# One kernel of six layers: mLSTM loop rebuilt around a kept transposed input, and top-2 routing rounds taken strictly in turn

### Which function is being tuned?

```python
# x is [32, 256, 128]
x = x + 0.5 * _L0_ffn_ref(_layernorm(x))          # expert choice, 8 experts
x = x + _L0_attn_ref(_layernorm(x))               # RWKV
x = x + 0.5 * _L0_ffn_ref(_layernorm(x))
x = x + 0.5 * _L1_ffn_ref(_layernorm(x))          # top 2 of 8 experts
x = x + _L1_attn_ref(_layernorm(x))               # mLSTM
x = x + 0.5 * _L1_ffn_ref(_layernorm(x))          # top 2 of 8 experts

def mlstm_parallel(q, k, v, ig, fg):              # 4 heads of 32
    lf_cum = jnp.cumsum(jax.nn.log_sigmoid(fg), axis=-1)
    log_D = jnp.where(causal, lf_cum[..., :, None] - lf_cum[..., None, :] + ig[..., None, :], neg_inf)
    m = jnp.max(log_D, axis=-1, keepdims=True)
    D = jnp.exp(log_D - m)
    C = jnp.einsum('bhid,bhjd->bhij', q, k) / jnp.sqrt(jnp.float32(DH)) * D
    n = jnp.maximum(jnp.abs(C.sum(axis=-1, keepdims=True)), jnp.exp(-m))
    return jnp.einsum('bhij,bhjd->bhid', C, v) / (n + BACKEND_EPS)

# then: normalized per head, times sigmoid(x @ Wo), @ Wdown
# _L1_ffn_ref: scores = x @ w_gate; the two best experts of each token, softmax of their two scores as gates
```

### What was edited?

The diff has two parts. (The expert loop's `name` fetches a block's four words with one register load in both kernels.)

In the mLSTM the transposed input of all 32 elements stays on chip from the first pass (`xT` grows from 2 to 32 elements), so that the second normalization, its transposes and the evictions of these are gone. Keys are stored once, and each head's scores contract over that head's own 32 rows. The decay weights are one exponential on ScalarE, over all 384 columns of each head; the causal mask is set on its result by two selects on GpSimd, where VectorE had added the bias and a mask ahead of the exponential. All engines' orders within a step change, the update of X comes one step later, the output gate has four buffers, and the loops are unrolled.

In the top-2 layers the order of `choose` and `page` becomes choose 0, page 0, choose 1, page 1 and so on, and TensorE and ScalarE place their parts (`rank`, `gate_exp`) to fit; normalizations of the next round's elements stand between `choose` and `page`.

```diff
     MIXED = P - (M1 - P)
     UP = 2 * M1
     WC = 2 * UP + 4 * C
-    EXP_AFTER = (RB + 1, 2 * RB + 5)
-    RANK_AFTER = (RB + 3, 3 * RB + 3)
+    EXP_AFTER = (RB, 2 * RB, 3 * RB)
+    RANK_AFTER = (RB - 1, 2 * RB - 1, 3 * RB - 1)
     CHUNKS = (0, P, 2 * M1 - P)
...
-    ORDER = (("choose", 0), ("page", 0), ("choose", 1), ("choose", 2), ("page", 1), ("choose", 3), ("page", 2), ("page", 3))
+    ORDER = tuple(itertools.product(range(ROUNDS), ("choose", "page")))
...
         ready = 0
-        for part, r in self.ORDER:
-            while part == "choose" and ready < min(B, self.RB * (r + 2)):
+        for r, part in self.ORDER:
+            while ready < min(B, self.RB * (r + 1 + (part == "page")) + 1):
                 norm(ready)
                 ready += 1
             (choose if part == "choose" else page)(r)
...
-        self.xT = f("xT", [P, 2, T])
+        self.xT = f("xT", [P, B, T])
...
-        self.ks = f("k", [P, 2, NH, T])
+        self.ks = f("k", [P, 2, T])
         self.vx = f("v", [P, 2, TP, NH, DH + 1])
-        self.th = f("o_tanh", [P, 2, TP, C])
+        self.th = f("o_tanh", [P, self.THR, TP, C])
...
-    def steps(self, eng, step):
-
-        pipeline(eng, step, 0, B + 1, 4, B - 3)
+    def steps(self, step):
+
+        for s in range(B + 4):
+            step(s, s % 2)
...
-        def turn(b, u):
-            pe.wait_ge(self.xa_done, b + 1)
-            need(pe, sh.x_done, self.x0 + b - 3)
+        def project_qk(b):
+            need(pe, self.qk_done, b)
+            pe.matmul(self.pq[:, 0:T], self.wq[:, :], self.xT[:, b, :], start=True, stop=True)
+            pe.matmul(self.pq[:, T:2 * T], self.wk[:, :], self.xT[:, b, :], start=True, stop=True).then_inc(self.qk_ready, 1)
+
+        def project_vo(b):
+            need(pe, self.vo_done, b)
             for t in range(TP):
-                i = pe.transpose(self.pm[:, t * P:(t + 1) * P], self.norm.xn[:, u, t, :], ident[:, :])
-            i.then_inc(self.yT_ready, 1)
-
-        def project_qk(b, u):
-            pe.wait_ge(self.yT_done, b + 1)
-            need(pe, self.qk_done, b)
-            pe.matmul(self.pq[:, 0:T], self.wq[:, :], self.xT[:, u, :], start=True, stop=True)
-            pe.matmul(self.pq[:, T:2 * T], self.wk[:, :], self.xT[:, u, :], start=True, stop=True).then_inc(self.qk_ready, 1)
-
-        def project_vo(b, u, t):
-            need(pe, self.vo_done, b)
-            i = pe.matmul(self.pvo[:, t * 2 * C:(t + 1) * 2 * C], self.xT[:, u, t * P:(t + 1) * P], self.wvo[:, :],
-                          start=True, stop=True)
-            if t == TP - 1:
-                i.then_inc(self.vo_ready, 1)
+                i = pe.matmul(self.pvo[:, t * 2 * C:(t + 1) * 2 * C], self.xT[:, b, t * P:(t + 1) * P], self.wvo[:, :],
+                              start=True, stop=True)
+            i.then_inc(self.vo_ready, 1)
 
         def scores(b, u):
             pe.wait_ge(self.qk_done, b + 1)
-            for h in range(NH):
-                need(pe, self.ct_done, NH * (b - 1) + h + 1)
-                pe.matmul(self.ps[h][:, 0:T], self.ks[:, u, h, 0:P], self.qs[:, u, :], start=True, stop=True)
-                pe.matmul(self.ps[h][:, T:T + P], self.ks[:, u, h, P:T], self.qs[:, u, P:T], start=True,
+            need(pe, self.ct_done, NH * b)
+            rows = [slice(DH * h, DH * h + DH) for h in range(NH)]
+            for h, k in enumerate(rows):
+                pe.matmul(self.ps[h][:, 0:T], self.ks[k, u, 0:P], self.qs[k, u, :], start=True, stop=True)
+            for h, k in enumerate(rows):
+                pe.matmul(self.ps[h][:, T:T + P], self.ks[k, u, P:T], self.qs[k, u, P:T], start=True,
                           stop=True).then_inc(self.s_done, 1)
...
-        def turn_back(b, u, newest):
+        def turn_back(b, u):
             pe.wait_ge(self.hg_done, b + 1)
-            need(pe, self.yT_done, newest)
             need(pe, sh.x_done, self.x0 + b)
...
         def step(s, u):
-            if inside(s + 1):
-                turn(s + 1, 1 - u)
             if inside(s):
                 scores(s, u)
+            if inside(s - 3):
+                out(s - 3, 1 - u)
+            if inside(s + 1):
+                project_qk(s + 1)
+                project_vo(s + 1)
+            if inside(s):
+                for h in range(NH):
+                    attend(s, u, h)
             if inside(s - 2):
-                turn_back(s - 2, u, s + 2 if inside(s + 1) else B)
-            if inside(s + 1):
-                project_qk(s + 1, 1 - u)
-            if inside(s - 2):
-                out(s - 2, u)
-            for h in range(NH):
-                if inside(s):
-                    attend(s, u, h)
-                if h < TP and inside(s + 1):
-                    project_vo(s + 1, 1 - u, h)
+                turn_back(s - 2, u)
 
         sh.start(pe, self.x0)
         pe.wait_ge(sh.consts, sh.N_CONSTS)
-        pe.wait_ge(self.setup, 2 + Rwkv.SETUP)
+        pe.wait_ge(self.setup, 1 + Rwkv.SETUP)
         turn_first(0, 0)
-        pipeline(pe, score, 0, B - 1, 2, B - 3)
+        for b in range(B):
+            score(b, b % 2)
         turn_gates()
         pe.wait_ge(self.cols_done, 1)
-        turn(0, 0)
-        project_qk(0, 0)
-        for t in range(TP):
-            project_vo(0, 0, t)
-        self.steps(pe, step)
+        project_qk(0)
+        project_vo(0)
+        self.steps(step)
 
     def scalar(self, act):
         def xT(b, u):
             act.wait_ge(self.xT_ready, b + 1)
-            need(act, self.scored, b - 1)
-            act.activation(self.xT[:, u, :], self.ps[u][:, 0:T], ACT.Copy).then_inc(self.xT_done, 1)
-
-        def x2T(b, u):
-            act.wait_ge(self.yT_ready, b + 1)
-            need(act, self.vo_ready, b - 1)
-            act.activation(self.xT[:, u, :], self.pm[:, 0:T], ACT.Copy).then_inc(self.yT_done, 1)
+            act.activation(self.xT[:, b, :], self.ps[u][:, 0:T], ACT.Copy).then_inc(self.xT_done, 1)
 
         def qk(b, u):
             act.wait_ge(self.qk_ready, b + 1)
             need(act, self.s_done, NH * (b - 1))
             act.activation(self.qs[:, u, :], self.pq[:, 0:T], ACT.Copy, scale=float(DH) ** -0.5)
-            for h in range(NH):
-                k = slice(DH * h, DH * h + DH)
-                i = act.activation(self.ks[k, u, h, :], self.pq[k, T:2 * T], ACT.Copy)
-            i.then_inc(self.qk_done, 1)
+            act.activation(self.ks[:, u, :], self.pq[:, T:2 * T], ACT.Copy).then_inc(self.qk_done, 1)
 
         def vo(b, u):
             act.wait_ge(self.vo_ready, b + 1)
             need(act, self.av_done, b - 1)
-            need(act, self.hg_done, b - 1)
+            need(act, self.hg_done, b - self.THR + 1)
             src = self.pvo[:, :].rearrange("p (t n) -> p t n", t=TP)
             act.activation(self.vx[:, u, :, :, 0:DH], src[:, :, 0:C].rearrange("p t (h d) -> p t h d", h=NH), ACT.Copy)
-            act.activation(self.th[:, u, :, :], src[:, :, C:2 * C], ACT.Tanh, scale=0.5).then_inc(self.vo_done, 1)
-
-        def decay_later(b, u):
+            act.activation(self.th[:, b % self.THR, :, :], src[:, :, C:2 * C], ACT.Tanh, scale=0.5).then_inc(self.vo_done, 1)
+
+        def decay(b, u):
 
             act.wait_ge(self.row_in[u], 8 * (b - u) + 16)
             need(act, self.ct_done, NH * (b - 1))
             for h in range(NH):
-                act.activation(self.logd[:, u, h, P:T], self.run_row[:, u, h, P:T], ACT.Exp,
-                               bias=self.aT[:, 0, bass.ds(NH * b + h, 1)])
-
-        def decay(b, u):
-
-            act.wait_ge(self.logd_done, b + 1)
-            d = self.logd[:, u, :, :].rearrange("p h (c n) -> p h c n", n=P)[:, :, 0:3:2, :]
-            act.activation(d, d, ACT.Exp).then_inc(self.d_done, 1)
+                n = NH * b + h
+                act.activation(self.logd[:, u, h, 0:T], self.run_row[:, u, h, :], ACT.Exp, bias=self.aT[:, 0, n:n + 1])
+                i = act.activation(self.logd[:, u, h, T:], self.run_row[:, u, h, P:T], ACT.Exp, bias=self.aT[:, 1, n:n + 1])
+            i.then_inc(self.d_done, 1)
 
...
         def step(s, u):
             if inside(s + 1):
-                x2T(s + 1, 1 - u)
-            if inside(s):
-                decay(s, u)
-            if inside(s - 2):
-                hT(s - 2, u)
+                qk(s + 1, 1 - u)
+                vo(s + 1, 1 - u)
             if inside(s - 1):
                 square(s - 1, 1 - u)
             if inside(s + 1):
-                decay_later(s + 1, 1 - u)
-            if inside(s + 1):
-                qk(s + 1, 1 - u)
-            if inside(s + 1):
-                vo(s + 1, 1 - u)
+                decay(s + 1, 1 - u)
             if inside(s):
                 avc(s, u)
+            if inside(s - 2):
+                hT(s - 2, u)
 
         self.sh.start(act, self.x0)
-        pipeline(act, xT, 0, B - 1, 2, B - 3)
+        for b in range(B):
+            xT(b, b % 2)
         act.wait_ge(self.gates, 1)
```

(89 more changed lines are left out.)

### What did one profiled run look like?

The page is one execution under the profiler, slowest core; times in us unless marked ns, Lnnn a source line. Parts: engine busy times, 40 slices in busy tenths (PEclk is TensorE's granted clock), DMA queues, the critical chain, the costliest instruction groups (busy, mean ns, idle before and its releaser), DMA issues.

```text
span 1989.7 us, 42086 instructions
## 1 busy us (share of the span) xinstructions
PE 1533.6 (77%) x10496; PEld 1430.5 (72%) x10496; DVE 1483.6 (75%) x4465; ACT 1027.4 (52%) x2548; POOL 1048.6 (53%) x1639
## 2 busy tenths in 40 slices
PE   6399999578756999978049995469899978069993
PEld 6299999466645999977049994358888867059993
DVE  6769898688876788888627776658878877447774
ACT  2388888222314888852126663136666642036662
POOL 3527786678852355443644445405666653644442
PEclk9999999798976999996569998559999975579997
DMA  4111010370001111002122223011111100122215
GB/s 169 33 34 37 29 35 9 94 168 0 0 1 49 33 33 34 25 5 107 40 61 67 63 54 88 7 35 64 53 53 63 53 22 23 49 62 67 63 44 170
DMA packets 95551, 104.31 MB, mean 52 GB/s; under 512 B 12328, under 2 KB 75965, under 8 KB 94880
## 3 DMA queue, kind: packets, MB, share of 16 engines
q1 hardware_dynamic: 85472, 85.09, 14.5%
q0 software_dynamic: 9920, 17.35, 2.6%
HBM read 67.94 MB, written 37.97 MB: 53 GB/s over the span
## 4 chain that ended last, share of the span: by engine, by line
PE 53%; DVE 25%; issue 10%; POOL 4%; ACT 2%; DMA 2%; DVEq 1%; SPq 1%; ACTq 0%; POOLq 0%
PE banks L542 5%; PE banks L531 3%; PE banks L522 3%; PE banks L1030 3%; PE banks L524 3%; PE banks L523 3%; PE banks L1043 3%; PE banks L1032 3%; PE banks L1031 3%; DVE rwkv_over L1533 3%; PE banks L1045 3%; PE banks L1044 3%; PE banks L1065 3%; DVE bnstats L241 3%; DVE mlstm_log_decay L1961 2%
## 5 line engine op out<-in xcount | busy, mean ns | idle before, releaser
L809 POOL DMA_INDIRECT rt_y<-top_y,top_xs x182 | 178.7, 982 | 230.0 <-DVE top_y L766 207.5
L1250 DVE TENSOR_TENSOR choice_hlo<-choice_h,choice_hhi 128x512 fp32r<-128x512 f32 x256 | 172.5, 715 | 49.1 <-ACT choice_hhi L1127 48.2
L802 POOL DMA_INDIRECT rt_rows<-top_payload,top_slot x128 | 130.6, 1020 | 110.8 <-DVE top_slot L722 73.6
L1119 ACT ACTIVATE choice_h<-banks 128x512 f32<-128x512 f32 x256 | 152.3, 600 | 61.8 <-PE banks L1032 48.7
L752 DVE SCALAR_TENSOR_TENSOR top_h<-top_silu,top_xs,banks 128x176 f32<-128x176 f32 x364 | 128.5, 394 | 41.4 <-ACT top_silu L596 40.4
L1030 PE MATMUL banks<-choice_xin_hi,ec_w_hi 128*128 128x256 f32 x512 | 146.7, 287 | 6.1 <-ACT choice_xin_lo L1112 4.7
L1043 PE MATMUL banks<-choice_hhi,ec_w_hi 128*128 128x256 f32 x512 | 145.7, 285 | 2.9 <-DVE choice_hlo L1250 2.9
L1127 ACT ACTIVATE choice_hhi<-choice_h 128x512 fp32r<-128x512 f32 x256 | 146.6, 625 | 0.0
L1032 PE MATMUL banks<-choice_xin_hi,ec_w_lo 128*128 128x256 f32 x512 | 144.8, 283 | 0.0
L1031 PE MATMUL banks<-choice_xin_lo,ec_w_hi 128*128 128x256 f32 x512 | 144.7, 283 | 0.0
L1045 PE MATMUL banks<-choice_hhi,ec_w_lo 128*128 128x256 f32 x512 | 143.3, 280 | 0.0
(11 more groups left out here) (303 smaller groups left out, 5676.7 us busy)
## 6 DMA issues: line engine op xcount, KB each, us to landing
choice_token_row<-choice_tokens SPq DMA_DIRECT2D x64, 256.0 KB, 3.1
mlstm_run_row<-mlstm_run SPq DMA_DIRECT2D x32, 512.0 KB, 3.6
rt_rows<-rt_blank SPq DMA_DIRECT2D x2, 6188.0 KB, 35.8
top_xs<-rt_rows SPq DMA_DIRECT2D x182, 68.0 KB, 1.8
top_y_in<-rt_y SPq DMA_DIRECT2D x16, 512.0 KB, 7.2
X<-in_x SPq DMA_DIRECT2D x8, 512.0 KB, 6.8
ec_stage<-in_ec_w SPq DMA_DIRECT2D x2, 2048.0 KB, 15.6
out_x<-X SPq DMA_DIRECT2D x8, 512.0 KB, 7.4
```

What stands on the lines that cost most here:

```text
L809: pool.indirect_dma_start(d.y[self.run], bass.IndirectOffsetOnAxis(ap=at, axis=0), self.y[:, u % self.YR, :], None, bounds_check=NT * P - ...
L1250: dve.tensor_tensor(flat(self.hlo), self.h[:, c, :], flat(self.hhi).bitcast(F32), ALU.subtract).then_inc(self.hlo_done, 1)
```

### What were the times without the change?

| | before |
|---|---|
| median of 3 runs | 1990.86 us (1990.62 to 1991.52) |
| time of the profiled execution | 1991.48 us |
| its span | 1989.7 us |
| TensorE matmuls busy | 1533.6 us (77%) |
| VectorE busy | 1483.6 us (75%) |
| ScalarE busy | 1027.4 us (52%) |
| GpSimd busy | 1048.6 us (53%) |
| chain that ended last, by engine | PE 53%, DVE 25%, issue 10%, POOL 4%, ACT 2%, DMA 2% |
| mean granted TensorE clock | 0.865 of full speed |

### Faster or slower?

The kernel now needs 2.8% less time.

| | before | after |
|---|---|---|
| median | 1991.19 us (1990.62 to 1991.95) | 1936.41 us (1931.78 to 1939.79) |
| profiled execution: span | 1989.7 us | 1930.0 us |
| mean granted TensorE clock | 0.865 | 0.859 |

The change makes the kernel faster: the ratio is 0.9723, with a 95% interval of 0.9701 to 0.9745, so 54.8 us by the medians where 77 were forecast. The time lies in the range. The two profiled executions differ by 59.7 us, since the profiled one of after was its fastest.

What follows compares the result with a forecast made beforehand. The prediction took TensorE's queue plus its waits on a round trip through ScalarE, VectorE and GpSimd to bound the mLSTM loop. Loop 54, start 3 and routing 20 made 77 us, so 1914 us, range 1880 to 1962.

Steps and rivals of the forecast that it cites:

- The bound before: mLSTM loop: TensorE's queue, 182.9 us of 200, plus its waits on a round trip through ScalarE, VectorE and GpSimd.
- loop term: mLSTM loop: 1.7 us less for each of 32 elements, 54 us in all.
- The 32-row scores: mLSTM loop: matmuls on separate 32-row strips run side by side, saving most of the scores, whose 256-column part took 57.8 us.
- The decay weights: mLSTM loop: VectorE loses the log decay, 2.5 us per element; ScalarE's exponentials grow by an estimated 0.7 us.
- The new bound and the clock: mLSTM loop after the change: ScalarE's loop bounds next, at about 7.5 us per element.
- the way to end slower: mLSTM loop: TensorE is granted the lower clock throughout, near 11.5 us an element, about 2040 us; slower given 0.05.
- The old round: mLSTM loop before the change: about 9.2 us per element, from 22 elements in 200 us.
- The sum: Whole kernel: 54 + 3 + 20 = 77 us gained, so 1914 us.
- Start of the loop: mLSTM start: dropping the second transposes and the key memset saves 3 us.
- Routing: Top-2 layers: in strict turn the scatters run through, first page some 2 us later; 9 to 12 us each, 20 in all.

### Why was the prediction right in direction and 22 us too high in the gain?

**The measured outcome and its main cause.** The kernel went from 1991.19 to 1936.41 us. In the traces about 40 us came from the mLSTM loop, where an element took 7.76 us instead of 9.05, and 16 us from the routing. The loop's main cause is that a round trip between two engines was opened. In the kernel before, VectorE worked through its queue of some 7.4 us per element, at whose end its output gate released ScalarE, which then evicted v, the gate and, last, the attention sums, and only these let VectorE begin the next element; VectorE waited 1.09 us there. Exchanging those evictions on ScalarE in the kernel before, and nothing else, gave 29 us (1963.24 beside 1992.49) and brought the loop from 9.05 to 8.10 us; unrolling the pass on top of it gave 6 us more.

The changed kernel opens the round trip by another means: the output gate has four buffers instead of two, so that the eviction of v and gate waits for the gate of four elements back. ScalarE's wait for the gate, 27.3 us in 160 before, is gone from its trace. That the buffers do this is read from the code and the trace; they weren't tried by themselves. VectorE still waits 1.4 us an element for the sums, which now stand behind eight exponentials, but its own queue is 5.8 us instead of 7.4. How the last 11 of the loop's 40 us divide among the unrolling, the kept input, the moved decay weights and the new orders isn't shown.

**The bound before.** The prediction read the bound as TensorE's queue, busy 91% of the loop, plus TensorE's waits on a round trip through the other engines, and so credited the gain to fewer scores and transposes and to the log decay. That step failed. Storing keys once and running the scores over 32 rows in the kernel before took 13 us of TensorE's work out of 160 and left the loop at 9.04 us; the kernel took 1987.54 us, 4.0 less, and by the traces at most 0.4 of that came from the loop. TensorE's share was high because its queue was nearly as long as the round trip; it didn't set it. The sums' wait behind the gate, worth the most of all that was tried, stands nowhere in the prediction's sum; that its loop term of 54 us came near the measured 40 is in part luck.

**The 32-row scores.** The forecast that the four heads' matmuls run side by side was right: the 256-column part takes 0.53 us instead of 1.73, 3.3 times less. The Trainium skill (TensorE: Matmul & The Clock Gate, Measured speedup vs the span model) gives 3.07 times for four row tiles at 512 columns, and this trace agrees roughly. Their worth was misread: with the scores over 128 rows again (of keys that aren't masked by head, so that the numbers are others) the changed kernel took 1939.01 us, only 2.6 us more.

**The decay weights.** The forecast took VectorE's 2.5 us per element as part of the gain, and let ScalarE's exponentials grow by 0.7 us; they grew by 1.2 (from 2.3 to 3.5 us an element). With VectorE adding bias and mask again, the changed kernel took 1934.39 us, no different. Once the round trip is open, the loop takes 8.03 us with TensorE's queue full (scores over 128 rows), 7.94 us with VectorE's fuller queue, and 7.76 in the changed kernel's fastest execution. These lie so close that undoing either part changes the median by less than 3 us.

**The new bound and the clock.** The prediction put the new round at 7.5 us and named ScalarE's loop (copies, square, exponentials, eviction, behind the first steps on the heads and the centring) as what bounds it. Where the granted clock is 1.00 this was right in part, and the round even shorter, 7.05 us. The chain that ended last in the changed kernel, from 1372.5 to 1386.5 us, runs through no matmul; a part of it (start, us):

```profile
1372.98 1.64 POOL mlstm_n L2022
...
1375.32 1.36 POOL mlstm_log_decay L2002 x2
...
1380.94 0.38 ACT mlstm_av L1820
...
1381.75 0.58 DVE mlstm_n L1944
```

It is a round over three engines, once in 14 us for two elements: some 5.3 us on GpSimd (per-head scales, selects, centring), 3.5 on ScalarE (the end of the square, exponentials, eviction of the sums) and 5.1 on VectorE. ScalarE is a part of it, and the forecast left out the selects and most of GpSimd's share. Where the clock is 0.81, for most of the middle of the loop (1428 to 1508 us and some us on either side), the chain passes through TensorE's matmuls too and an element takes 8.46 us. The term is mis-sized by this: its mean is 7.76 us. By an estimate from these figures, (7.76 - 7.05) x 31 = 22 us went there. The prediction had the lower clock only as the way to end slower. Doing the 256-column scores twice, about 0.4 us more work per element on the engine that was thought scarce, held the clock at 0.98 in that stretch and made the kernel 16.8 us faster (1919.65 us). So part of the expected gain was made on TensorE and given back by its clock. The Trainium skill (TensorE: Matmul & The Clock Gate, What's actually happening) says that the throttled state is the default and that activity releases it; this run agrees in direction.

**The old round.** 9.2 us was forecast for it and 9.05 measured, 5 us over the loop. It was a slip in the working: 22 elements in 200 us are 9.1 us each.

**The sum.** In the traces the loop gave 40.0 us of the 54 forecast, the start 2.0 of 3, the routings 15.7 of 20, and 2.0 more lie elsewhere: 59.7 of 77. The other 4.9 us of the shortfall are that the traced execution of the changed kernel was its fastest.

**Start of the loop.** 3 us were forecast for the dropped transposes and the memset. From the first block of the top-2 layer to the first attention eviction the traces differ by 2.0 us, with the first pass unchanged.

**Routing.** The mechanism was right, and 20 us were forecast. In the kernel before with the strict order alone the time fell by 16.3 us. The 64 scatters, which had waited for slots three times, wait once and span 80.7 us instead of 90.3 in the second top-2 layer. The term was too large since it allowed 9 to 12 us a layer; by the traces it is 7.1 and 8.6. The scatters' span itself shrank by 9.2 and 9.6 us, but they begin 2.2 and 1.0 us later.

**A cost that the prediction did not have.** GpSimd's two selects per element stand where VectorE does its small steps on 128x8 numbers. Timelines of VectorE and GpSimd in the kernel after:

```profile
1448.76 0.54 DVE L1943 TENSOR_TENSOR mlstm_n<-mlstm_n,mlstm_emT 128x8 f32<-128x8 f32 x1
1449.34 0.56 DVE L1944 TENSOR_SCALAR mlstm_n<-mlstm_n 128x8 f32<-128x8 f32 x1
1449.94 0.20 DVE L1945 RECIPROCAL mlstm_n<-mlstm_n 128x8 f32<-128x8 f32 x1
...
1448.65 1.22 POOL L2002 TENSOR_SCALAR_AFFINE_SELECT mlstm_log_decay<-mlstm_log_decay 128x512 f32<-128x512 f32 x2
```

The same two steps took 0.17 us each in the kernel before. The first ends as the first select does, the second as the second does. The Trainium skill (SBUF — State Buffer, SBUF: two separate sides) says that GpSimd shares a port pair with those instructions of VectorE that have two SBUF inputs or run in a 2-port mode, and that the one which starts first holds it for its whole instruction; the trace agrees, as both steps end with a select. These two steps together take up to 0.8 us more per element, on a stretch that often lies on the chain, and the selects' own 1.36 us for every two elements lies on it where the clock is 1.00. What this costs in all was not tried.

### What carries over to other kernels?

Ask of a pipelined loop which queue's last instruction releases its own first one through another engine, and how long it waits there; an eviction that stands behind a wait it doesn't need may cost more than the work that one thinks of moving (here 29 us for exchanging two calls, 3 to 4 us for scores in a third of their time). When a limit is removed, test the next ones by undoing one part at a time: several of them may lie within a few per cent of each other, and then each part seems worthless though one had to be there. On TensorE, read the granted clock next to the busy share: here it fell to 0.81 with the scores packed and waits below 1 us, and most of the work saved on TensorE was given back.

### What did the hardware show that was not expected?

- The granted clock fell to 0.81 (alternating between 1.2 and 2.4 GHz from element to element) with TensorE busy 91% and no gap above about 1 us, after stretches of 33-column matmuls and short waits; with duplicated score matmuls it was 0.98, and with scores over 128 rows 1.00 for most of the loop. The busy share alone doesn't tell: with the decay weights divided as before TensorE was busy 94.7% at a clock of 0.82, as the same work takes longer at the lower clock.
- A select of GpSimd over 128x512 elements (0.68 us) held up 128x8 instructions of VectorE from 0.17 to 0.56 us.
- The changed kernel's times spread over 8.0 us (1931.78 to 1939.79), those of the kernel before over 1.3 us in the same comparison and over 4.4 and 4.9 us in two later ones. The four runs' mean clocks differ too (0.853 to 0.859), but they don't order the times, so the cause of the spread stays open.
